# The gate and latent product in full float32 on one whole copy of the projection, with earlier bias and x loads and new instruction lists

**Profiler page.** How to read it: one execution, slowest core, us unless ns; L and a number is a source line. 1 busy time by engine, 2 the same in 40 slices (tenths; PEclk the granted TensorE clock), 3 DMA queues, 4 the chain that set the end, 5 groups by cost and what they waited for, 6 DMA issues and landing times.

```text
span 416.4 us, 7196 instructions
## 1 busy us (share of the span) xinstructions
PE 384.9 (92%) x2224; PEld 334.7 (80%) x2224; DVE 289.2 (69%) x526; ACT 257.4 (62%) x351; POOL 241.3 (58%) x229
## 2 busy tenths in 40 slices
PE   8798999999889999999999999999999999979870
PEld 8787898989789986888878888888878888869760
DVE  0159899699953448978878787877877887874510
ACT  2054646457275537787877777787868777783610
POOL 5000687777777103186577567686647858486361
PEclk9898999999999999999999999999999999998955
DMA  5994168938868397679889898899998799998942
GB/s 156 246 285 135 49 211 282 320 134 285 298 206 285 61 308 237 220 222 232 217 178 256 212 224 209 222 258 327 359 320 231 181 248 306 324 230 181 258 46 31
DMA packets 66252, 93.57 MB, mean 225 GB/s; under 512 B 19295, under 2 KB 48086, under 8 KB 65622
## 3 DMA queue, kind: packets, MB, share of 16 engines
q1 hardware_dynamic: 52798, 77.98, 58.8%
q0 software_dynamic: 13296, 15.08, 21.1%
q10 hardware_dynamic: 120, 0.06, 0.0%
HBM read 94.48 MB, written 30.18 MB: 299 GB/s over the span
## 4 chain that ended last, share of the span: by engine, by line
PE 55%; DMA 14%; POOL 8%; DVE 7%; issue 7%; POOLq 3%; SPq 3%; ACT 2%; DVEq 0%; ACTq 0%
PE h_banks L737 15%; PE y_banks L758 14%; PE y_banks L691 8%; DMA out_x<-res,sid_sb 8%; PE h_banks L673 8%; POOL out_x L573 5%; PE t_banks L776 3%; PE t_banks L628 3%; DMA x_in<-in_x 2%; PE h_banks L606 2%; DMA w_ring<-w_dram 2%; DVE act_lo L1054 1%; PE t_banks L701 1%; DMA rows_sb<-in_cond_w,cond_sb 1%; POOLq L549 1%
## 5 line engine op out<-in xcount | busy, mean ns | idle before, releaser
L573 POOL DMA_INDIRECT out_x<-res,sid_sb x70 | 117.9, 1685 | 81.7 <-DMA out_x<-res,sid_sb 41.9
L1054 DVE TENSOR_TENSOR act_lo<-act_full,act_hi 128x1024 fp32r<-128x1024 f32 (+3 forms) x92 | 106.7, 1161 | 29.3 <-ACT act_full L898 15.1
L1296 DVE SCALAR_TENSOR_TENSOR scaled<-h_banks,cond_bd 128x1024 f32<-128x1024 f32 (+3 forms) x76 | 86.5, 1139 | 43.8 <-PE h_banks L737 42.9
L737 PE MATMUL h_banks<-xc_hi,w_ring 128*128 128x512 f32 (+3 forms) x304 | 95.3, 396 | 8.3 <-DMA w_ring<-w_dram 5.5
L517 POOL DMA_INDIRECT rows_dram<-payload,slot_idx x64 | 71.7, 1120 | 32.5 <-issue 18.0
L758 PE MATMUL y_banks<-act_hi,w_ring 128*128 128x512 f32 (+3 forms) x304 | 79.3, 384 | 0.0
L915 ACT ACTIVATE act_hi<-scaled 128x1024 fp32r<-128x1024 f32 (+3 forms) x76 | 75.0, 987 | 0.6 <-PE y_banks L758 0.6
L917 ACT ACTIVATE act_full<-scaled 128x1024 f32<-128x1024 f32 (+3 forms) x76 | 74.8, 984 | 0.0
L737 PEld LDWEIGHTS h_banks<-xc_hi,w_ring 128*128 128x128 f32 x304 | 51.7, 191 | 20.1 <-DMA w_ring<-w_dram 6.6
L758 PEld LDWEIGHTS y_banks<-act_hi,w_ring 128*128 128x128 f32 x304 | 56.9, 195 | 10.3
L737 PE MATMUL h_banks<-xc_lo,w_ring 128*128 128x512 f32 (+3 forms) x152 | 58.0, 381 | 0.0
(11 more groups left out here) (149 smaller groups left out, 666.0 us busy)
## 6 DMA issues: line engine op xcount, KB each, us to landing
w_ring<-w_dram SPq DMA_DIRECT2D x76, 512.0 KB
cond_bd<-s_dram SPq DMA_DIRECT2D x64, 512.0 KB, 5.2
w_dram<-w_ring SPq DMA_DIRECT2D x8, 1024.0 KB, 6.6
x_in<-in_x SPq DMA_DIRECT2D x8, 512.0 KB, 7.0
res<-in_experts_raw SPq DMA_DIRECT2D x4, 1024.0 KB, 11.0
out_x<-x_in SPq DMA_DIRECT2D x8, 512.0 KB, 4.5
rows_sb<-rows_dram SPq DMA_DIRECT2D x16, 256.0 KB, 4.2
rows_dram<-in_pad_rows SPq DMA_DIRECT2D x5, 328.0 KB, 4.5
```

Source lines behind the costliest of these rows:

```text
L573: pool.indirect_dma_start(out, bass.IndirectOffsetOnAxis(ap=sid_sb[:, i % SID_RING, j, GROUP_SIZE:PER_GROUP], axis=0), res[:, i % 2, j * H ...
L737: last = pe.matmul(h_banks[:, s, m * BANK:m * BANK + SIZE[i]], w, v, start=n == 0, stop=n == 2)
L1054: dve.tensor_tensor(lo, full, hi.bitcast(f32), ALU.subtract).then_inc(act_lo_ready, 1)
L1296: dve.scalar_tensor_tensor(pair(scaled, i, u), h, 0.0, scale, ALU.max, ALU.mult).then_inc(scaled_ready, 1)
```

**Timings so far.**

- median of 3 runs: 418.45 us (416.21 to 419.1)
- profiled execution's own time: 418.28 us
- its span: 416.4 us
- mean granted TensorE clock: 0.963
- PE (TensorE) busy: 384.9 us, 92%
- DVE (VectorE) busy: 289.2 us, 69%
- ACT (ScalarE) busy: 257.4 us, 62%
- POOL (GpSimd) busy: 241.3 us, 58%

**Task.**

```python
xc = einsum('bct,bcd->bdt', x, weights[conditions])        # 128 x 32 x 256
scores = sigmoid(xc @ gate_w.T); sb = scores + gate_bias   # 32 experts
# the 2 best of 4 groups by the sum of their 2 best; then the 8 best experts
wsel = wsel / wsel.sum(-1, keepdims=True) * 2.5
x_lat = xc @ fc1_w.T                                       # latent, 128 wide
h = relu2(einsum('tl,eil->eti', x_lat, w1)) * cw.T[:, :, None]
routed = einsum('eti,eli->tl', h, w2) @ fc2_w.T
shared = relu2(xc @ shared_up_w.T) @ shared_down_w.T
return x + shared + routed
```

**Modification.** The projection is copied whole from PSUM to SBUF by ScalarE, into one of two buffers (a new one, and s_t, which is free then). The high part and the low part are made from that copy. The gate and latent product takes the copy and unrounded weights and runs in full float32: 8 matmuls for a block instead of 24. The bias and the fourth x block are loaded sooner; the third and fourth store of split weights and the fourth raw load come later. The lists of TensorE, ScalarE and VectorE in the first stage are put in a new order, and small gate tiles move into buffers that are there already (left out below).

```diff
@@ -71,10 +71,9 @@
 UP0 = 0
 DOWN0 = UP0 + HALVES * SHARED
 GF = LAT + EXPERTS
-GF0 = DOWN0 + SHARED_CHUNKS * H
-FC2_0 = GF0 + HALVES * GF
+FC2_0 = DOWN0 + SHARED_CHUNKS * H
 SMALL = FC2_0 + H
-REST = SMALL - GF0
+GATE = HALVES * GF
 
 
 K0 = 0
...
@@ -121,6 +120,8 @@
         cond_sb = sb("cond_sb", [P, 1], i32)
         xc_hi = sb("xc_hi", [P, XC_RING, HALVES, BANK], f32r)
         xc_lo = sb("xc_lo", [P, XC_RING, HALVES, BANK], f32r)
+        xc_even = sb("xc_even", [P, HALVES, BANK])
+        gate_w = sb("gate_w", [P, HALVES, GF])
         small_hi = sb("small_hi", [P, SMALL], f32r)
         small_lo = sb("small_lo", [P, SMALL], f32r)
 
...
@@ -151,15 +152,18 @@
...
+        xc_full = [xc_even[:, :, :], s_t[:, :, :]]
...
@@ -316,8 +323,11 @@
                     sp.wait_ge(w_lo, 2 * g)
                 sp.dma_start(raw_experts, experts_raw[g]).then_inc(raw_loaded, DMA)
 
-            sp.dma_start(raw_rest, rest_w).then_inc(rest_loaded, DMA)
+            sp.dma_start(gate_w[:, :, :].rearrange("q a c -> q (a c)"), rest_w[:, 0:GATE]).then_inc(gate_loaded, DMA)
+            sp.dma_start(raw_fc2, rest_w[:, GATE:GATE + H]).then_inc(rest_loaded, DMA)
             load_x(0)
+            sp.dma_start(bias_sb[:, :], gate_b.rearrange("(a e) -> a e", a=1).to_broadcast([P, EXPERTS]))\
+                .then_inc(bias_loaded, DMA)
             half = B // 2
             sp.wait_ge(cond_gathered, DMA)
             for h in range(2):
...
@@ -337,10 +347,8 @@
                     sp.dma_start(raw_up, up_w).then_inc(up_loaded, DMA)
                     sp.dma_start(raw_down, down_w).then_inc(down_loaded, DMA)
             load_x(2)
+            load_x(3)
             load_raw(0)
-            load_x(3)
-            sp.dma_start(bias_sb[:, :], gate_b.rearrange("(a e) -> a e", a=1).to_broadcast([P, EXPERTS]))\
-                .then_inc(bias_loaded, DMA)
             sp.dma_start(ids_sb[:, :], ids).then_inc(consts_loaded, DMA)
             sp.dma_start(region_sb[:, :], region).then_inc(consts_loaded, DMA)
             sp.dma_start(consts_sb[:, :], table_consts).then_inc(consts_loaded, DMA)
...
@@ -367,15 +375,13 @@
                 sp.wait_ge(shared_stored[b % X_RING], DMA)
                 load_x(b + X_RING)
 
+            store_shared(0)
             store_split(0)
             load_raw(1)
-            store_shared(0)
             next_x(0)
+            store_shared(1)
             store_split(1)
             load_raw(2)
-            store_shared(1)
-            store_split(2)
-            load_raw(3)
             store_shared(2)
 
             row_of, group_of, col_of, need_of = [], [], [], []
...
@@ -433,11 +439,12 @@
             sp.wait_ge(table_ready, 1)
             read_table(0)
             read_group(0)
+            store_shared(3)
+            store_split(2)
+            load_raw(3)
             splits_stored(0)
             for u in range(PAIRS):
                 load_weights(0, u)
-            store_shared(3)
-            store_split(3)
             store_shared(4)
             sp.wait_ge(pads_stored, GROUPS * DMA)
             sp.wait_ge(dummy_stored, DMA)
...
@@ -451,6 +458,7 @@
                 read_table(i)
                 load_sid(i)
             store_shared(5)
+            store_split(3)
             for u in range(PAIRS):
                 load_scale(0, u)
             load_rows(2)
...
@@ -592,7 +600,7 @@
                 if s in slot_user:
                     free, count_of_free = slot_user[s]
                     pe.wait_ge(free, count_of_free)
-                slot_user[s] = ({"p": xc_lo_ready, "u": relu_ready, "e": scaled_ready}[kind], n + 1)
+                slot_user[s] = ({"p": xc_full_ready, "u": relu_ready, "e": scaled_ready}[kind], n + 1)
                 slot_of[kind, n] = s
                 return s
 
...
@@ -609,11 +617,9 @@
                 last.then_inc(xc_ready, 1)
 
             def gate_and_latent(b):
-                pe.wait_ge(xc_hi_ready, b + 1)
-                pe.wait_ge(xc_lo_ready, b + 1)
+                pe.wait_ge(xc_full_ready, b + 1)
                 if b == 0:
-                    pe.wait_ge(wt_hi, 1)
-                    pe.wait_ge(wt_lo, 1)
+                    pe.wait_ge(gate_loaded, DMA)
                 else:
                     pe.wait_ge(lat_copied, b)
                     pe.wait_ge(scores_ready, b)
...
@@ -621,11 +627,9 @@
 
                         pe.wait_ge(rank_read, ranks[0])
                 for j in range(BT):
-                    terms = [t for a in range(HALVES) for t in three(
-                        *(v[:, b % XC_RING, a, j * P:(j + 1) * P] for v in (xc_hi, xc_lo)),
-                        *(w[:, GF0 + a * GF:GF0 + (a + 1) * GF] for w in (small_hi, small_lo)))]
-                    for n, (v, w) in enumerate(terms):
-                        last = pe.matmul(gf_tiles[:, j // 2, j % 2, :], v, w, start=n == 0, stop=n == len(terms) - 1)
+                    for a in range(HALVES):
+                        last = pe.matmul(gf_tiles[:, j // 2, j % 2, :], xc_full[b % 2][:, a, j * P:(j + 1) * P],
+                                         gate_w[:, a, :], start=a == 0, stop=a == HALVES - 1)
                 last.then_inc(lat_ready, 1)
                 gates[0] += 1
 
...
@@ -786,26 +790,26 @@
             shared_up(0)
             rank(0)
             shared_up(1)
+            gate_and_latent(3)
             project(4)
-            gate_and_latent(3)
             shared_up(2)
             rank(1)
             shared_up(3)
             gate_and_latent(4)
             project(5)
             shared_down(0)
-            shared_down(1)
             gate_and_latent(5)
             shared_up(4)
             rank(2)
             shared_up(5)
             project(6)
+            shared_down(1)
+            gate_and_latent(6)
             shared_down(2)
-            gate_and_latent(6)
             shared_down(3)
             shared_up(6)
+            rank(3)
             shared_up(7)
-            rank(3)
             project(7)
             shared_up(8)
             gate_and_latent(7)
...
@@ -862,13 +866,20 @@
 
             act.wait_ge(const_step, 1)
             act.activation(table_load[:, :], zero[:, :], ACT.Sigmoid).then_inc(table_loaded, 1)
-            round_small(rest_loaded, small_hi[:, GF0:SMALL], raw_rest)
+            round_small(rest_loaded, small_hi[:, FC2_0:SMALL], raw_fc2)
+
+            def copy_projection(b):
+                act.wait_ge(xc_ready, b + 1)
+                if b >= 2:
+                    act.wait_ge(lat_ready, b - 1)
+                    act.wait_ge(xc_hi_ready, b - 1)
+                    act.wait_ge(xc_lo_ready, b - 1)
+                act.activation(xc_full[b % 2], h_banks[:, slot_of["p", b], :].rearrange("q (a t) -> q a t", a=HALVES), ACT.Copy)\
+                    .then_inc(xc_full_ready, 1)
 
             def round_projection(b):
-                act.wait_ge(xc_ready, b + 1)
-                act.activation(xc_hi[:, b % XC_RING, :, :],
-                               h_banks[:, slot_of["p", b], :].rearrange("q (a t) -> q a t", a=HALVES), ACT.Copy)\
-                    .then_inc(xc_hi_ready, 1)
+                act.wait_ge(xc_full_ready, b + 1)
+                act.activation(xc_hi[:, b % XC_RING, :, :], xc_full[b % 2], ACT.Copy).then_inc(xc_hi_ready, 1)
 
             def latent_and_scores(b):
                 act.wait_ge(lat_ready, b + 1)
...
@@ -946,50 +957,57 @@
                 act.activation(res[:, i % 2, part * BANK:part * BANK + n], t_banks[:, 1, 0:n], ACT.Copy)\
                     .then_inc(res_ready, 1)
 
+            copy_projection(0)
             round_projection(0)
+            copy_projection(1)
             round_projection(1)
+            latent_and_scores(0)
             round_small(up_loaded, small_hi[:, UP0:DOWN0], raw_up)
-            round_small(down_loaded, small_hi[:, DOWN0:GF0], raw_down)
-            latent_and_scores(0)
+            round_small(down_loaded, small_hi[:, DOWN0:FC2_0], raw_down)
+            copy_projection(2)
+            latent_and_scores(1)
             round_projection(2)
-            latent_and_scores(1)
+            copy_projection(3)
             round_projection(3)
+            latent_and_scores(2)
             round_weights(0)
-            latent_and_scores(2)
             relu_shared(0)
             square_shared(0)
             relu_shared(1)
-            round_projection(4)
             square_shared(1)
             latent_and_scores(3)
+            copy_projection(4)
+            round_projection(4)
             relu_shared(2)
             relu_shared(3)
             latent_and_scores(4)
+            copy_projection(5)
             round_projection(5)
             square_shared(2)
+            latent_and_scores(5)
+            relu_shared(4)
+            copy_projection(6)
+            round_projection(6)
             square_shared(3)
-            latent_and_scores(5)
+            latent_and_scores(6)
+            relu_shared(5)
+            square_shared(4)
+            square_shared(5)
```

(93 more changed lines are left out.)

**Predicted.** Until the experts start, TensorE's list was taken to set the order. Gains of 3.5 + 3 + 2 = 8.5 us, less about 1 for new collisions, gave 411 us, range 404.5 to 417.

**After the run.** The edit cost 0.97% of the run time.

The changed kernel takes 421.59 us in the median of 18 runs (418.31 to 423.57), the kernel before 418.64 us in 18 runs: ratio 1.0097, 95% interval 1.0072 to 1.0122. It is 3 to 4 us slower (2.95 us by the medians, 4 by the ratio); forecast were 411 us and 404.5 to 417. The profiled execution took 420.58 us with a span of 418.8.

The account below looks back on a forecast made before the run.

Parts of the forecast that it names:

- Eight gate products save about 3.5 us: TensorE, first stage: 8 full-float32 matmuls take 2.2 us instead of 2.65 per block; 3.5 us saved, up to 7.
- Earlier x, and the gate waiting for one copy only: TensorE's start: most of the 2.0 us wait goes and the slow gate product may run at usual pace; 2 to 4 us.
- VectorE's weight remainder, put into slacker time: VectorE: one weight split moves to after 120 us, cutting TensorE's 3.1 us wait for residual additions by 1 to 3 us.
- ScalarE's copies fit, with some lateness: ScalarE, first stage: eight added copies of about 1.03 us should fit, as it is busy 11.03 of 20 us there.
- The expert stage only shifts: Expert stage: same work, should only shift; the scatter of the routed rows is fed earlier too.
- The rival, that the second expert tile would wait for its weights: Expert stage: late fourth weight split costs some 12 us of wait, giving 422 us; slower by over 1% had chance 0.05.

Follow-up runs that it names:

- the version that started earliest: Changed kernel with VectorE's last rank reading and ScalarE's rounding of the second weight group both moved later; 417.45 us, ratio 0.9988 to the kernel before.

**Why the prediction was wrong.**

The prediction took TensorE's list as what sets the order of the first stage: with the list shortened and its holes filled, everything behind would move forward by 8.5 us, less about 1 for collisions, to 411 us. The kernel went from 418.64 to 421.59 us. Two steps failed. The new place of VectorE's work was put down as a gain of 2 us and made TensorE's waits longer; and what is gained on TensorE moves the experts forward only as far as the rows are there: GpSimd's last scatter ended at 131.44 us in the changed kernel, 2.6 us sooner than before.

**The main cause of the slowdown is a step of VectorE's new list.** It reads the last ranks (the places of tokens among those that chose the same group) before it marks the eight largest, and stands there 2.9 us for TensorE's rank product. TensorE in turn waits 3.96 us (1.70 before) for the residual addition behind it, and its next down unit takes 4.60 us instead of 3.11, since the granted clock is 0.66 from 111 to 116 us. With the changed kernel's rank reading alone put back to its old place the kernel took 418.35 us, a ratio of 0.9999 (0.9968 to 1.0029) to the kernel before, where the whole change has 1.0097 (1.0072 to 1.0122).

**Why nothing was gained: GpSimd's row scatters are a second limit of the first stage.** The profile before had the row, and the prediction did not use it (instructions, ns min/median/max, first and last start):

```profile
L517 POOL DMA_INDIRECT rows_dram<-payload,slot_idx x64: 956/962/1967, 43.2 to 133.1; - x64
```

64 scatters follow each other from 43.2 to 134.1 us; their rows are asked for at 135.86 us, land 2.3 us later, and TensorE uses them at 138.37, without a wait. The balance was all but exact. In seven versions of the kernel this chain took 91 to 94 us, whatever TensorE did. After the rows come, TensorE's list needs another 12 us to the first expert product. With the order of both engines put right, and the weights and the last x block brought in sooner, TensorE had no hole at the last projection and was 3.8 us earlier at the last count than in the changed kernel; it then waited 3.95 us for the rows, since the chain ended at 134.62 us there, and the kernel took 419.49 us. A pause of 4.31 us put on GpSimd ahead of the second batch made that wait 7.88 us and the kernel 3.85 us slower, at 423.34 us (4 runs). What the changed kernel could have had was therefore the earlier start of its chain (38.85 for 43.20 us), less what it took longer (92.6 us for 90.9): 2.6 us at most, an estimate. The best version, with ScalarE's rounding of the second weight group moved back as well as the rank reading, took 417.45 us, which can't be told from the kernel before (ratio 0.9988, 0.9948 to 1.0028). No run made the chain shorter, so what a shorter one would give is not shown, and neither is why its length differs by 3 us.

The Trainium skill, "Perfetto Trace Analysis", section "Identifying the Most-Contended Engine", says to take the engine with the highest occupancy first, and to judge TensorE's headroom by other measures, its weight loads among them. Here that is TensorE with 92% before (its weight loads had 80%), and 6.1 us less of its work gave nothing; GpSimd was at 58%, and at 15.73 of 20 us from 80 to 100 us. The measurement decides: a chain on the less busy engine that started late and was used right at its end limited this stage beside TensorE. The Trainium skill, "GPSIMD Engine Reference", section "4. When to use GPSIMD", says that cores of GpSimd itself write the descriptors of a DMA issued there. By that each scatter has a price on the engine, and the rows agree: 0.96 us each in the median, and 0.30 us between two.

Point by point:

- Eight gate products save about 3.5 us, scaled from the projection's time: right. One takes 2.34 us from first start to last end instead of 2.81, 0.47 us or 3.8 us for eight.
- Earlier x, and the gate waiting for one copy only, give 2 to 4 us: right for the start. TensorE was 6.22 us ahead at the fifth gate product, 2.4 of it from the shorter products. The rest is the wait that went (2.0 us), and products no longer slowed behind it.
- VectorE's weight remainder, put into slacker time, gives 1 to 3 of the 3.1 us that TensorE waits for the residual additions: this step failed, and in sign. That wait grew to 5.4 us, by the place of the rank reading. With the rank reading put back it was 2.8 us, so the rest of VectorE's new order gave 0.3 us there.
- What was overlooked beside it: the *first* remainder (the low part of the first weight group) was postponed as well, from 54.3 to 68.9 us. The next weights and the last x block were therefore issued together at 73 to 74 us, the x block took 11.8 us to land instead of 3.8, and TensorE stood 3.95 us at its last projection, and lost about 2.5 us more by the clock behind that. Moving ScalarE's rounding of these weights out of the way alone did not help (421.03 us): TensorE then waited 3.63 us for the x block. With the remainder and its store in their earlier places the hole at the last projection was gone, and one of 2.25 us had come up before it.
- ScalarE's copies fit, with some lateness, about 1 us in all: not measured by itself. With the gate and the copies alone in the old order the kernel took 420.3 us, with new waits of 0.88 and 1.56 us on ScalarE; it also waited 1.35 us for VectorE's reading of ranks, and 2.68 us for the rows, with a slow clock behind that. Which part of this the copies cause stays open.
- The expert stage only shifts: roughly. From the first expert product to the span's end it took 266.1 us before and 264.3 after, and 267.6 in the version that started earliest (148.95 us). In that version the fourth split store stood straight in front of the loads of the expert scales, and four of them took 9.9 to 10.3 us (4.3 to 7.9 before); that the store is the cause was not tested. How much of the rest is the last tiles' scatter-adds stays open.
- The rival, that the second expert tile would wait for its weights, did not come: TensorE's waits for expert weights fell from 5.5 to 3.8 us. That the measured time lies near the 422 us of this rival is chance.

**What to carry to other kernels.**

Before a gain on the busiest engine is added up, look for what the next stage takes from the other engines: if an unbroken chain elsewhere ends where its result is first used, a gain on the busiest engine ends in a wait for it. In a list that an engine works through in order, moving a step that frees a buffer also moves the loads queued behind it; find the last transfer that hangs on it. And a step that reads another engine's late result belongs behind the work that doesn't need it.

**What the runs showed of the hardware.**

- Holes of TensorE of much the same length had different prices. After 3.95, 3.96 and 3.63 us of idle time the granted clock was 0.67, 0.66 and 0.61 over the 5 to 8 us that follow, and 1.5 to 2.8 us were lost beside the hole. After 2.68 us, in the version with the new gate in the old lists, it was 0.67 from 140 to 145 us; after 3.02 us, in the version with the ranks read later and the weights rounded later, it was 1.00 over the next 8 us, and why is not shown:

```profile
86.00:94.00 8.00, 8.00 (x56) 7.52 (x56) 5.88 (x7) 3.27 (x5) 6.48 (x6) 1.00 0.69 243
```

- After 7.88 us of waiting, in the version with the pause on GpSimd, it was at the lower of its two levels, 1.2 GHz, for the next 6 us:

```profile
142.00:148.00 6.00, 5.88 (x28) 5.88 (x29) 0.00 (x0) 0.65 (x3) 1.64 (x4) 0.50 0.49 94
```

- The same 512 KB load of an x block landed 3.8 us behind its issue when SyncE had issued nothing else in the 5 us ahead of it, and 11.8 us behind it when two 1 MB stores and a 1 MB load had been issued in the 4 us ahead of it.
